# Attention with output weights: in a two-level fp16 kernel, values times output weights before the softmax weighing, from the second image on

## The chip, the core and the metric

The kernel runs on one core of one Trainium2 chip. The core has engines with instruction streams of their own that meet only at semaphores: PE (TensorE, the matmuls), ACT (ScalarE), DVE (VectorE), POOL (GpSimd) and SP (SyncE, which here issues the DMAs). The metric is the device time of one execution in microseconds (us).

## The reference, cut to what matters

```python
# x (8, 32, 32, 256); W_qkv (256, 4*3*256); W_out (4*256, 256); b_out (256)
xf = x.reshape(B, -1, C)                                  # 8 images, N=1024 tokens, C=256
qkv = jnp.einsum('bnc,cd->bnd', xf, W_qkv)
q, k, v = jnp.split(qkv.reshape(B, -1, h, 3 * C), 3, axis=-1)     # h=4 heads of width 256
atten = jnp.einsum('bihd,bjhd->bijh', q, k) * C ** -0.5
atten = jax.nn.softmax(atten, axis=2)
res = jnp.einsum('bijh,bjhd->bihd', atten, v).reshape(B, -1, h * C)
res = jnp.einsum('bnd,dc->bnc', res, W_out) + b_out + xf
```

## The kernel before

**Algebra.** Per head, A = Wq·Wkᵀ and M = Wv·Wout are made once. Scores are (x·A)·xᵀ, and the output of a head is (P·x)·M, where P are the unnormalized exponentials. Every operand of a matmul is split into two fp16 parts (high and low), and each product is three matmuls (high·high, high·low, low·high), so "three" stands behind each count below.

**Units.** k counts image and head (32 in all, `PAIRS`). Each k has two halves of 512 queries, f = 2k + half, and each half has two units, n = 2f + u, of 256 queries in two rows of 128. One unit computes scores of 256 queries against 1024 keys by seven products (a Strassen form): the score products "1", "2", "6", "5", "7", "4", "3" of three 512-column matmuls each, in this order on PE. ACT copies three of them out of PSUM (`copied`), and DVE joins them in `join_11`, `join_22`, `join_21`, `join_12` (`summed`), which also keep the row maximum. Then `bias_of`, the two exponentials of ACT (`exps`: once as the high fp16 part, once in fp32 with the row sum), and `probs_part` on DVE for the low part. SP issues a DMA transpose for each part of each row (`probs_turned`). `join_12`, its bias and the exponentials of row 1 fall into the next unit.

**What is laid between the score products.** In units with u = 0 the queries of the next half are computed, also by seven products (`q_product`, 21 matmuls of 256 columns), with ACT copies `q_run`, DVE joins `q_join`, POOL sums `q_sums`, and the splits `q_part` (ACT) and `q_low` (DVE). Over both units of a half PE weighs: y = xᵀ·Pᵀ of the half two before (`weigh`, 48 matmuls of 512 columns, weights `x_nat`, moving data `probs_t`). Then ACT copies and DVE splits y (`y_part`), PE multiplies it with M (`out_bank`, 24 matmuls of 256 columns, in units with u = 1), and DVE adds the result, times the row's factor, to `x_res` (`add_out`, four instructions at the end of a unit with u = 1; then `join_12` of the same unit follows at the start of the next one).

**Order.** It is written out by hand, one list for each engine; a semaphore count guards each tile. In one half PE runs 90 matmuls of 512 columns (42 scores, 48 weighing) and 45 of 256 (21 queries, 24 output). POOL's `prepare` makes a quarter of the next image ready in each k.

Of the kernel before, what the change touches and what calls it, by code (L numbers as in the profile page):

```python
# [23 lines left out]
PREV_BANKS = (0, 1, 6, 7)  # L24

LAST_Y_BANKS = ((2, 3), (4, 5))
LAST_BANKS = (6, 7, 0, 1)

TOP = 2.0 ** 14
A_TOP = 2.0 ** 12  # L30
X_TOP = 2.0 ** 12
# [12 lines left out]
AS2, AS3, AS4, AS1 = range(4)  # L44

# [6 lines left out]
def attention(nc, x, w_qkv, w_out, b_out, out):  # L52
# [14 lines left out]
    RESULT = 1.0 / (Y_DOWN * X_TOP * TOP)  # L67

    with ExitStack() as ctx:  # L69
# [10 lines left out]
        x_nat = sb("x_nat", [P, 2 * 4, 2, 4, P], F16)  # L80
# [3 lines left out]
        probs_t = sb("probs_t", [P, 2, 2, JT, GROUP], F16)  # L84
# [10 lines left out]
        t_nat = sb("t_nat", [P, 2, 4, P], F16)  # L95
        ident = sb("ident", [P, P], F32)
# [30 lines left out]
        pt32 = probs_t[:].rearrange("p a b j i -> p (a b j i)").bitcast(F32)  # L127
# [14 lines left out]

        seen = {b: m_raw for b in range(SLOTS, B)}
# [10 lines left out]
        def col(i):  # L154
            return cols[:, i:i + 1]

# [61 lines left out]

        last_made = sem("last_made")
        ly_made, ly_high, ly_split = sem("ly_made"), sem("ly_high"), sem("ly_split")  # L220
# [16 lines left out]
        def _(sp):  # L237
# [10 lines left out]
            load_head(0)  # L248
            for h in range(1, HEADS):
                load_head(h)  # L250
# [13 lines left out]
            def turn_tile(f, u, row, half, early):  # L264
# [3 lines left out]
                if u == 0 and row == 0 and not early:  # L268
                    sp.sem_inc(sp_begun, 1)
                    sp.wait_ge(y_made, 2 * (f - 2) + 2)  # L270
                sp.sem_inc(sp_begun, 1)
                for part_ in range(2):
                    if part_:
                        sp.wait_ge(probs_split, 2 * (2 * f + u) + row + 1)
                        sp.sem_inc(sp_begun, 1)
                    sp.dma_start_transpose(probs_t[:, half, part_, :, q * P:(q + 1) * P],
                                           probs_n[:, row, part_, :]).then_inc(probs_turned[row], 16)

            def turn_unit(f, half, u, early):
                for row in range(2):  # L280
                    turn_tile(f, u, row, half, early)

            def turn_quarter(k, i, par):
# [4 lines left out]
                for g in range(2):  # L288
                    dst = x_turn[:, bass.ds(par * 4 + 2 * g, 2), :, :, i * P:(i + 1) * P].rearrange(
                        "p l n c q -> p (l n c) q")  # L290
                    if g == 0:
# [12 lines left out]
            def load(b):  # L304
# [3 lines left out]
                sp.wait_ge(x_loaded, 16 * (b - SLOTS))  # L308
                sp.sem_inc(sp_begun, 1)
# [12 lines left out]
            def turn_pair(k, i, par, first, prep):  # L322
                early = first and k == 0
                if early:

                    sp.wait_ge(a_made, HEADS)
                turn_unit(2 * k, 0, 0, early)
# [4 lines left out]
                turn_unit(2 * k, 0, 1, early)  # L332
                if prep and not early:
                    if first and k == 1:
                        turn_quarter(0, 0, par)
                    else:
                        turn_quarter(k, i, par)
# [3 lines left out]
                turn_unit(2 * k + 1, 1, 0, early)  # L341
# [4 lines left out]
                turn_unit(2 * k + 1, 1, 1, early)  # L346
                if first and k == 1:
                    turn_quarter(k, i, par)

            def turn_image(b, prep, loads):  # L350
                for h in range(HEADS):
                    turn_pair(HEADS * b + h, h, (b + 1) % 2, False, prep)
# [5 lines left out]
            for h in range(HEADS):  # L358
                turn_pair(h, h, 1, True, True)
            with sp.Fori(1, B - SLOTS + 1) as b:  # L360
# [3 lines left out]
            turn_image(B - 1, False, False)  # L364

            base = 1 + GT * 2 * HEADS * (B - 1)
            slot = (B - 1) % SLOTS
            def store_tiles(done, half, q, count):
                sp.wait_ge(added, base + GT * (2 * HEADS - 1) + done)
                t = tile_of(half, q)  # L370
# [3 lines left out]
            store_tiles(0, 0, 0, 2)  # L374
            store_tiles(0, 0, 2, 2)
            store_tiles(2, 1, 0, 2)
            store_tiles(3, 1, 2, 1)
            store_tiles(4, 1, 3, 1)
            sp.wait_ge(stored, 16 * (B - 1 + 5))

        @block.tensor
        def _(pe):
# [15 lines left out]

            def half_product(bank, h, c):
# [1233 lines left out]
```

## Time and profile before

| | us |
|---|---|
| median of 3 runs | 1604.34 (1602.86 to 1604.76) |
| the profiled execution, its time | 1603.29 |
| its span | 1601.5 |
| busy: PE, DVE, ACT, POOL | 1589.5, 1266.3, 1083.1, 506.0 |

The span runs from the first to the last instruction, and 1.8 us of the profiled time lie outside it. A PE that is busy 99% of the span hardly ever waits, but its matmuls overlap in the records: one of 512 columns is drawn 379 ns long and the next starts after some 216 ns. So the price of a matmul is read from the distance between starts, not from its length. The granted clock is at its higher level, 2.4 GHz, in all slices.

### The profile page before, as it was taken

Reading aid. Unit: us, or ns where it says so; the run is one execution under the profiler, and the core shown is the slowest. Engines: PE = TensorE matmul, PEld = TensorE weight load, DVE = VectorE, ACT = ScalarE, POOL = GpSimd, SP = SyncE. Lnnn points to the kernel's source line nnn. Section 1 sums busy time; section 2 is a strip of 40 time slices with the busy share of each in tenths; the row PEclk is TensorE's granted clock in tenths of the full one; section 3 lists DMA queues with packets and bytes.
Section 4 is the critical chain, followed back from the end, with each engine's and each line's share of the span. In section 5 each row is a group of like instructions: output and inputs, shape, how many; then the busy total and the mean of one; then the engine's idle time right before and its main releaser. Section 6 shows DMA issues by size and latency. Waiting matters only on the chain. (4 is left out here: it accounts for less than half of the span.)

```text
span 1601.5 us, 33913 instructions
## 1 busy us (share of the span) xinstructions
PE 1589.5 (99%) x8802; PEld 867.9 (54%) x8802; DVE 1266.3 (79%) x2647; ACT 1083.1 (68%) x1630; POOL 506.0 (32%) x592
## 2 busy tenths in 40 slices
PE   8999999999999999999999999999999999999999
PEld 6455555555555555555555555555555555555556
DVE  6889987878778877778878788787787787777774
ACT  6767666666766766766666667667667667666663
POOL 4275321343322442323433223333223433201010
PEclk9999999999999999999999999999999999999999
DMA  9567755565455564465545655555555554554544
GB/s 253 92 125 140 143 94 99 101 128 118 87 107 120 98 131 85 96 127 105 118 89 98 128 120 101 101 97 111 105 98 98 102 115 92 101 93 82 112 90 88
DMA packets 628275, 175.74 MB, mean 110 GB/s; under 512 B 604560, under 2 KB 627216, under 8 KB 628240
## 3 DMA queue, kind: packets, MB, share of 16 engines
q1 hardware_dynamic: 628240, 175.32, 55.1%
q8 instruction: 17, 0.28, 0.1%
q14 instruction: 18, 0.15, 0.0%
HBM read 16.91 MB, written 8.39 MB: 16 GB/s over the span
## 5 line engine op out<-in xcount | busy, mean ns | idle before, releaser
L520 PE MATMUL ps<-probs_t,x_nat 128*128 128x512 f16 x3024 | 723.3, 379 | 0.0
L432 PE MATMUL ps<-x_turn,q_t 128*128 (+1 forms) x2688 | 643.6, 379 | 2.1 <-DVE q_t L1132 1.1
L1188 DVE TENSOR_TENSOR wqk<-score,wqk 128x1024 f16<-128x1024 f32 x256 | 362.0, 1417 | 141.4 <-ACT score L904 141.1
L520 PEld LDWEIGHTS ps<-probs_t,x_nat 128*128 (+1 forms) x3024 | 295.8, 98 | 318.5
L432 PEld LDWEIGHTS ps<-x_turn,q_t 128*128 128x128 f16 x2688 | 261.7, 98 | 282.3 <-issue 2.5
L900 ACT ACTIVATE wqk<-score,exp_bias,exp_scale 128x1024 f16<-128x1024 f32 x256 | 316.5, 1236 | 132.3 <-DVE exp_bias L1250 132.2
L894 ACT ACTIVATE wqk<-ps 128x512 f32<-128x512 f32 x384 | 225.4, 587 | 244.5 <-PE ps L432 240.0
L904 ACT ACTIVATE score<-score,exp_bias,exp_scale 128x1024 f32<-128x1024 f32 x256 | 314.5, 1229 | 0.0
L1502 POOL TENSOR_TENSOR q_s<-q_s 128x256 f32<-128x256 f32 x63 | 46.6, 740 | 792.8 <-DVE q_s L1164 748.9
L1222 DVE CUSTOM_DVE_ANT_0 score<-wqk,ps 128x512 f32<-128x512 f32 x256 | 175.8, 687 | 112.4 <-ACT wqk L894 67.4
L1222 DVE CUSTOM_DVE_ANT_0 score<-wqk,ps,row_max 128x512 f32<-128x512 f32 x256 | 190.4, 744 | 22.7 <-DVE row_max L1222 20.3
L482 PE MATMUL ps<-wo,y_t 128*128 (+1 forms) x1488 | 182.7, 273 | 0.0
L482 PEld LDWEIGHTS ps<-wo,y_t 128*128 128x128 f16 x1488 | 145.6, 98 | 43.3
L1175 DVE TENSOR_TENSOR q_t<-q_s,q_t 128x768 f16<-128x768 f32 x126 | 147.0, 1167 | 1.4 <-POOL q_t L1513 1.4
L881 ACT ACTIVATE q_s<-ps 128x256 f32<-128x256 f32 x177 | 66.7, 377 | 74.2 <-PE ps L469 74.2
L870 ACT ACTIVATE q_t<-q_s 128x768 f16<-128x768 f32 x118 | 111.2, 942 | 0.0
L1209 DVE SCALAR_TENSOR_TENSOR x_res<-ps,row_fac,x_res 128x256 f32 (+1 forms) x248 | 102.8, 477 | 7.7 <-issue 5.0
L469 PE MATMUL ps<-x_turn,a_c 128*128 (+1 forms) x708 | 106.2, 273 | 1.5 <-DVE q_s L1164 1.5
L1164 DVE SCALAR_TENSOR_TENSOR q_s<-ps,q_s 128x256 f32<-128x256 f32 x236 | 99.4, 421 | 2.0
L886 ACT ACTIVATE y_t<-ps 128x512 f16<-128x512 f32 x126 | 73.8, 585 | 36.0 <-PE ps L520 35.9
L469 PEld LDWEIGHTS ps<-x_turn,a_c 128*128 (+1 forms) x708 | 69.1, 98 | 47.8 <-DVE q_s L1164 2.5
L1505 POOL TENSOR_TENSOR q_s<-q_s 128x256 f32<-128x256 f32 x63 | 46.2, 733 | 149.6 <-DVE q_s L1164 149.6
(137 smaller groups left out, 1038.7 us busy)
## 6 DMA issues: line engine op xcount, KB each, us to landing
probs_t<-wqk SPq DMA_TRANSPOSE x512, 3.1
x_res<-in_x_dram SPq DMA_DIRECT2D x7, 1024.0 KB, 5.6
out_dram<-x_res SPq DMA_DIRECT2D x7, 1024.0 KB, 4.6
wv<-in_x_dram SPq DMA_DIRECT2D x4, 1024.0 KB, 5.9
wqk<-in_L_conv_W_qkv_dram SPq DMA_DIRECT2D x4, 512.0 KB, 7.8
x_res<-in_x_dram SPq DMA_DIRECT2D x2, 512.0 KB, 4.0
wv<-in_L_conv_W_qkv_dram SPq DMA_DIRECT2D x2, 512.0 KB, 5.3
wo<-in_L_conv_W_out_dram SPq DMA_DIRECT2D x1, 1024.0 KB, 7.9
```

Of the source, the lines that this page charges most:

```text
L432: mm = pe.matmul(ps[:, bank, :], q_t[:, half, l, left, u * P:(u + 1) * P], x_blocks(k, g, r, n, c), start=(begin and (l, r) == (0, 0)), st ...
L469: mm = pe.matmul(ps[:, Q_BANK + bank, o * 2 * P:(o + 1) * 2 * P], left[0][:, bass.ds(head + (l * ASIZE + left[1] * P), P)], rhs, start=(na ...
L482: mm = pe.matmul(ps[:, Q_BANK + pair, i * C:(i + 1) * C], y_t[:, l, c, q0:q0 + P], m_w[:, bass.ds(head + (r * ASIZE + c * C), C)], start=f ...
L520: mm = pe.matmul(ps[:, Y_BANK + c, :], lhs, probs_t[:, half_of, r, j, :], start=(j == 0 and (l, r) == (0, 0)), stop=(j == JT - 1 and (l, r ...
L870: act.activation(q_t[:, par, 0, first:end].rearrange("p b q -> p (b q)"), q_s[:, first + 1:end + 1, :].rearrange("p b q -> p (b q)"), ACT. ...
L894: act.activation(part[:, slot, :], ps[:, U_BANK, :], ACT.Copy).then_inc(copied, 1)
L900: act.activation(probs_n[:, row, 0, :], score[:, row, :], ACT.Exp, bias=exp_bias[:, row:row + 1], scale=exp_scale[:, half:half + 1]).then_ ...
L904: act.activation(score[:, row, :], score[:, row, :], ACT.Exp, bias=exp_bias[:, row:row + 1], scale=exp_scale[:, half:half + 1], accum_out= ...
L1175: dve.tensor_tensor(q_t[:, par, 1, first:end].rearrange("p b q -> p (b q)"), q_s[:, first + 1:end + 1, :].rearrange("p b q -> p (b q)"), q ...
L1188: dve.tensor_tensor(probs_n[:, row, 1, :], score[:, row, :], probs_n[:, row, 0, :], ALU.subtract).then_inc(probs_split, 1)
L1209: dve.scalar_tensor_tensor(out=dst, in0=ps[:, Q_BANK + pair_, i * C:(i + 1) * C], scalar=row_fac[:, half, q:q + 1], in1=dst, op0=ALU.mult, ...
L1222: dve.tensor_tensor_reduce(score[:, row, keys * BANK:(keys + 1) * BANK], part[:, slot, :], ps[:, bank, :], 1.0, start, ALU.add, ALU.max, r ...
```

## The change

From the last unit of k = 4 (the first head of image 1) on, the order of the two products is turned round: x·M is made first, for keys, and P weighs it directly.

- `v_product` multiplies 128 + 128 keys of the next heads' image with the M of two heads at once, by seven products of three 256-column matmuls, in units with u = 1. The result ("merged" values) goes the way of the queries: `v_run` (3 ACT copies), `v_join` (4 DVE joins), `v_part` (ACT, 1024 elements), `v_low` (DVE, 1024 elements).
- `weigh_rows` replaces `weigh`, and `out_bank` and `y_part` go away: weights are now the turned probabilities of one 128-row tile (`unit_t`), moving data the 256 merged output columns, 48 matmuls of 256 columns in each unit, for the unit two before. PSUM bank `Y_BANK + u` gets the output rows themselves.
- `add_unit` (two DVE instructions for each unit) takes the place of `add_out`. In a unit with u = 0 it stands after the second `probs_part`; in a unit with u = 1 at the very end, behind the joins "22" and "21" of the value product. PE's weighing of unit n waits for `added >= 2n - 5`, the adds of unit n - 4 from the same bank; DVE makes them in its unit n - 1.
- The first merged values (10 tiles) are made plainly, in `begin_merging`: six 512-column matmuls a tile in two alternating banks, an ACT copy and a DVE split for each. POOL also combines M for the seven products (`m_combine`), with `mc_part` on ACT and DVE.
- Start and end are written anew: the first blocks and products stand in another order, head 3's weights are turned ahead of the first unit, and the end weighs two units of 48 matmuls and has no output product.
- PE's loop now runs over two images with head and parity fixed in the text, so fewer matmuls need registers.

The core of the diff:

```diff
+            def v_product(par, h, half, name):
+                bank, o, combined, block_, (t, n, c) = STEP_TABLE[name]
+                next_par, next_h = (par, 2) if h < 2 else (1 - par, 0)
+                i = 2 * (h % 2) + half
+                weights = (m_c if combined else m_w).rearrange("p (l h b q) -> p l h b q", l=2, h=HEADS, b=4)
                 for l, r in parts():
...
+            def weigh_rows(h, u, begin, end, turned):
+                at = (h // 2) * VSIZE + (h % 2) * C
+                for m in range(begin, end):
+                    row, j = m // 24, m % 24 // 3
+                    l, r = parts()[m % 3]
                     n, i = j // 4, j % 4
...
+                    if m % 24 == 0:
+                        pe.wait_ge(probs_turned[row], turned)
+                    mm = pe.matmul(ps[:, Y_BANK + u, row * C:(row + 1) * C], unit_t[:, u, l, j, row * P:(row + 1) * P],
+                                   merged[:, at + ((r * 4 + i) * 2 + n) * (2 * C):at + ((r * 4 + i) * 2 + n) * (2 * C) + C],
+                                   start=(m == 0), stop=(m % 24 == 23), skip_group_check=True)
...
+            def merged_unit(b, par, h, half, u, own, before, last_image):
...
+                score_product(par, half, u, "1", U_BANK, A11, (0, 0, 0), True)
+                pe.wait_ge(summed, 4 * (n - 1) + SUM["11"])
+                score_product(par, half, u, "2", C_BANK, A12, (0, 0, 1), True)
...
+                pe.wait_ge(added, 2 * n - 5)
+                pe.wait_ge(v_split, 8 * b + (1 + (4 * (of // 2) if h or half else -4)))
+                weigh_rows(of, u, 0, 6, 32 * (n - 1))
...
+                weigh_rows(of, u, 39, 48, None).then_inc(weighed, 1)
+                if own is not None:
+                    pe.wait_ge(qu_copied, 3 * own + COPY["u2"])
+                    product("7")
+                    product("4")
+                pe.wait_ge(summed, 4 * n + SUM["22"])
+                score_product(par, half, u, "3", B_BANK, S4, (0, 1, 1), False)
...
+            def add_unit(k_of, half, u, w):
+                dve.wait_ge(weighed, w + 1)
+                dve.wait_ge(fac_ready, 2 * k_of + half + 1)
+                dve.wait_ge(added, 1 + 2 * w)
+                for row in range(2):
...
+            def merged_unit(k, half, u, own, before):
+                f = 2 * k + half
+                n = 2 * f + u
...
+                if u == 0:
+                    row_inverses(f - 1, 1 - half)
+                    row_factors(k_of, f - 1, 1 - half)
+                    add_unit(k - 1, half, 1, n - 3)
+                join_11(n)
+                if own is not None:
+                    join_step(own, "11")
...
+                bias_of(n, half, 0, "21")
+                if own is not None:
+                    join_step(own, "22")
+                    join_step(own, "21")
+                if u == 1:
+                    add_unit(k_of, 1 - half, 0, n - 3)
```

Below is the end of a unit with u = 1 in DVE's list, in the loop of the kernel before: `join_21` (L1222 with its accumulator row), `bias_of` (L1250), four adds (L1209).

```order
L1222 ISA score,row_max<-wqk,ps,row_max 128x512 [waits summed]
L1222 ISA row_max 128x1
L1249 REGISTER_ALU
L1250 TENSOR_SCALAR exp_bias<-row_max,neg_scale 128x1 [waits summed]
L1204 ISA [waits fac_ready,out_made]
L1209 ISA [waits added]
L1209 SCALAR_TENSOR_TENSOR x_res<-ps,row_fac,x_res 128x256
```

The same place in the changed kernel: `bias_of` is L1613, the joins "22" and "21" of the values are L1484 (they write v_s, which lies in `y_t`), the adds L1527, and L1585 is `join_12`, with which the next unit begins.

```order
L1613 TENSOR_SCALAR exp_bias<-row_max,neg_scale 128x1 [waits summed]
L1478 REGISTER_ALU
L1483 ISA [waits qu_copied]
L1484 SCALAR_TENSOR_TENSOR y_t<-ps,y_t 128x256 [waits qp_made]
L1481 ISA
L1484 SCALAR_TENSOR_TENSOR y_t<-ps,y_t 128x256 [waits q_joined]
L1522 REGISTER_ALU [waits weighed]
L1523 ISA [waits fac_ready]
L1527 ISA [waits added]
L1527 SCALAR_TENSOR_TENSOR x_res<-ps,row_fac,x_res 128x256
L1527 ISA
L1527 SCALAR_TENSOR_TENSOR x_res<-ps,row_fac,x_res 128x256
```

Before, the adds stood behind the bias alone; now two joins that wait for the value product stand ahead of them.

PE's list of the changed kernel where a unit with u = 1 ends and one with u = 0 begins: the rest of score product "3", then "1" and "2" (all L498), then the first six weighing matmuls (L607). Ahead of these rows stand the value products "7" and "4", six matmuls.

```order
L498 MATMUL ps<-x_turn,q_t 128x512 x2
L945 ISA [waits qs_split]
L498 MATMUL ps<-x_turn,q_t 128x512 [waits copied]
L498 MATMUL ps<-x_turn,q_t 128x512 x2
L947 ISA
L498 MATMUL ps<-x_turn,q_t 128x512 [waits summed]
L498 MATMUL ps<-x_turn,q_t 128x512 x2
L951 ISA
L952 REGISTER_ALU [waits added]
L606 REGISTER_ALU [waits v_split]
L607 MATMUL ps<-pv 128x256 [waits probs_turned0]
L607 MATMUL ps<-pv 128x256 x5
```

In the kernel before, a unit with u = 1 ended in twelve output matmuls (L482), and `added` was first asked for by the query products, which stood behind the weighing:

```order
L520 MATMUL ps<-probs_t,x_nat 128x512
L743 REGISTER_ALU
L482 MATMUL ps<-wo,y_t 128x256 [waits q_joined]
L482 MATMUL ps<-wo,y_t 128x256 x11
L749 ISA
L432 MATMUL ps<-x_turn,q_t 128x512 [waits summed]
```

So the wait for the adds moved forward to the first matmul behind score product "2".

## Rows read from the trace of the kernel before

**Rows 1.** The page: the span and the busy time of each engine.

```profile
span 1601.5 us, 33913 instructions
PE 1589.5 (99%) x8802; PEld 867.9 (54%) x8802; DVE 1266.3 (79%) x2647; ACT 1083.1 (68%) x1630; POOL 506.0 (32%) x592
```

**Rows 2.** Timeline of PE from 849.5 us: start, length, what, count.

```profile
849.80 2.11 PE L520 MATMUL ps<-probs_t,x_nat 128*128 128x512 f16 x9
...
858.88 0.49 PE L469 MATMUL ps<-x_turn,a_c 128*128 x3
...
865.69 1.47 PE L482 MATMUL ps<-wo,y_t 128*128 x12
867.00 1.46 PE L520 MATMUL ps<-probs_t,x_nat 128*128 128x512 f16 x6
...
874.14 0.59 PE L520 MATMUL ps<-probs_t,x_nat 128*128 128x512 f16 x2
```

**Rows 3.** Groups by line and shape, whole span: busy us, mean ns, idle before.

```profile
L520 PE MATMUL ps<-probs_t,x_nat 128*128 128x512 f16 x3024 | 723.3, 379 | 0.0
...
L482 PEld LDWEIGHTS ps<-wo,y_t 128*128 128x128 f16 x1488 | 145.6, 98 | 43.3
...
L1182 DVE SCALAR_TENSOR_TENSOR y_t<-ps,y_t 128x512 f16<-128x512 f32 x126 | 85.7, 680 | 0.2 <-ACT y_t L886 0.2
L1175 DVE TENSOR_TENSOR q_t<-q_s,q_t 128x1024 f16<-128x1024 f32 x63 | 79.0, 1254 | 0.0
L886 ACT ACTIVATE y_t<-ps 128x512 f16<-128x512 f32 x126 | 73.8, 585 | 36.0 <-PE ps L520 35.9
...
L870 ACT ACTIVATE q_t<-q_s 128x1024 f16<-128x1024 f32 x59 | 61.8, 1048 | 0.0
```

**Rows 4.** Timeline of ACT in the same half.

```profile
857.21 0.60 ACT L894 ACTIVATE wqk<-ps 128x512 f32<-128x512 f32 x1 [2.07 <-PE ps L432]
...
859.41 0.38 ACT L881 ACTIVATE q_s<-ps 128x256 f32<-128x256 f32 x1 [0.92 <-PE ps L469]
...
866.51 0.84 ACT L870 ACTIVATE q_t<-q_s 128x768 f16<-128x768 f32 x1
```

**Rows 5.** Timeline of DVE around two half ends and inside one.

```profile
847.34 0.21 DVE L1250 TENSOR_SCALAR exp_bias<-row_max,neg_scale 128x1 f32<-128x1 f32 x1
847.66 1.66 DVE L1209 SCALAR_TENSOR_TENSOR x_res<-ps,row_fac,x_res 128x256 f32 x4
...
858.00 0.69 DVE L1222 CUSTOM_DVE_ANT_0 score<-wqk,ps 128x512 f32<-128x512 f32 x1 [1.36 <-ACT wqk L894]
...
860.23 0.88 DVE L1164 SCALAR_TENSOR_TENSOR q_s<-ps,q_s 128x256 f32<-128x256 f32 x2
862.85 1.22 DVE L1188 TENSOR_TENSOR wqk<-score,wqk 128x1024 f16<-128x1024 f32 x1 [0.81 <-ACT score L904]
...
866.16 1.62 DVE L1188 TENSOR_TENSOR wqk<-score,wqk 128x1024 f16<-128x1024 f32 x1 [1.16 <-ACT score L904]
...
872.08 1.66 DVE L1209 SCALAR_TENSOR_TENSOR x_res<-ps,row_fac,x_res 128x256 f32 x4 [0.18 <-issue]
```

**Rows 6.** Timeline of POOL in the same half.

```profile
866.65 1.18 POOL L1543 COPY pool_scale<-x_scale 128x1 f32 x1
```

**Rows 7.** Timeline of DVE at the end.

```profile
1581.45 0.68 DVE L1182 SCALAR_TENSOR_TENSOR y_t<-ps,y_t 128x512 f16<-128x512 f32 x1
...
1597.31 0.42 DVE L1453 SCALAR_TENSOR_TENSOR y_t<-ps,y_t 128x256 f16<-128x256 f32 x1 [2.49 <-ACT y_t L1031]
```

**Rows 8.** Timeline of PE at the end.

```profile
1575.71 0.81 PE L432 MATMUL ps<-x_turn,q_t 128*128 128x512 f16 x3
...
1582.29 1.47 PE L491 MATMUL ps<-wo,y_t 128*128 128x256 f16 x12 [0.58 <-DVE y_t L1182]
...
1597.79 0.83 PE L491 MATMUL ps<-wo,y_t 128*128 128x256 f16 x6 [0.28 <-DVE y_t L1453]
```

**Rows 9.** Timeline of PE at the first score product.

```profile
23.36 1.46 PE L432 MATMUL ps<-x_turn,q_t 128*128 128x512 f16 x6 [0.92 <-DVE q_t L1132]
24.65 1.04 PE L386 MATMUL ps<-ident,wqk 128*128 128x128 f32 x8
```

More of the change, by code:

```diff
@@ L757, in _, with merged_pair @@
+            def merged_pair(b, par, h, last_image):
+                for half in range(2):
+                    for u in range(2):
+                        own = step_of(HEADS * b + h, half, u)
+                        merged_unit(b, par, h, half, u, own, own - 1, last_image)
             for k in range(HEADS):
@@ new lines, in _ @@
+            pe.wait_ge(mc_split, HEADS)
+            for h in range(1, HEADS):
+                merged_pair(1, 1, h, False)
+            with pe.Fori(1, B // 2 - 1) as m:
+                for par in range(2):
+                    for h in range(HEADS):
+                        merged_pair(2 * m + par, par, h, False)
+            for h in range(HEADS):
+                merged_pair(B - 2, 0, h, False)
+            for h in range(2):
+                merged_pair(B - 1, 1, h, True)
+            for k, half, u, own, before in LAST_UNITS:
+                merged_unit(B - 1, 1, k % HEADS, half, u, own, before, True)
@@ L1007, in unit @@
                     c_part(*split_in[at])
+                if not first_image and not half:
+                    if u == 0:
+                        act.wait_ge(maxima_taken, 12)
+                    mc_part(u)
                 exps(n, half, u, 0)
@@ L1027, in _ @@
[L1027 to L1033 removed]
+            for half, u in ((0, 0), (0, 1), (1, 0)):
+                unit(FIRST_MERGED, half, u, False, False)
@@ L1035, in _ @@
+            begin_merging()
+            with act.Fori(FIRST_MERGED + 1, PAIRS - 2) as k:
+                merged_pair(k)
+            for k, half, u, own, before in LAST_UNITS:
+                merged_unit(k, half, u, own, before)
+            exps(4 * PAIRS - 1, 1, 1, 1)
         @block.vector
@@ L1394, in unit @@
                     add_out(k - 1, f - 2, half, 1)
+                if not first_image and (half or u):
+                    mc_part(half)
                 if at == (0, 0, 0):
@@ L1426, in _, with merged_pair @@
+            def merged_pair(k):
+                for half in range(2):
+                    for u in range(2):
+                        own = step_of(k, half, u)
+                        merged_unit(k, half, u, own, own - 1)
             for k in range(HEADS):
                 pair(k, True, False)
-            with dve.Fori(HEADS, PAIRS - 1) as k:
-                pair(k, False, False)
-            pair(PAIRS - 1, False, True)
-            f = 2 * PAIRS
-            finish_unit(2 * f - 1, 1)
-            probs_part(2 * f - 1, 0)
@@ new lines, in _ @@
+            for k, half, u, own, before in LAST_UNITS:
+                merged_unit(k, half, u, own, before)
+            n = 4 * PAIRS
+            finish_unit(n - 1, 1)
+            probs_part(n - 1, 0)
+            add_unit(PAIRS - 1, 0, 1, n - 3)
+            probs_part(n - 1, 1)
+            row_inverses(2 * PAIRS - 1, 1)
+            row_factors(PAIRS - 1, 2 * PAIRS - 1, 1)
+            add_unit(PAIRS - 1, 1, 0, n - 2)
+            dve.wait_ge(fac_ready, 2 * PAIRS)
+            dve.wait_ge(added, 2 * n - 1)
```

762 lines of the change are left out of this document (513 added, 249 removed).

## The prediction, made before the changed kernel ran

> **What bounds the kernel now.** First the page's busy shares [rows 1]: PE 99%, DVE 79%, ACT 68%. The reader is to see that no other engine can be the bound, and that whatever makes PE's list shorter counts only if PE still does not wait. Second, PE's timeline of one half [rows 2]: the weighing group at 849.80 us and the same group at 874.14 us lie 24.34 us apart, with no idle bracket between them. Third, the price of a matmul, by distances: twelve output matmuls of 256 columns start at 865.69 and the next group at 867.00, 1.31 us, so 0.1092 us each. The half has 90 matmuls of 512 and 45 of 256 columns, so (24.34 - 45 x 0.1092) / 90 = 0.2158 us for one of 512. The sum of PE's list is the half; PE waits for nobody in it.
>
> **The sum on PE.** In a half of the changed kernel stand 42 matmuls of 512 columns and 138 of 256 (21 queries, 21 values, 96 weighing): 42 x 0.2158 + 138 x 0.1092 = 24.13 us, 0.21 less than before. That is small because the product of 24 x 256 columns becomes one of 21 x 256, while the 48 wide weighing matmuls become 96 narrow ones at 0.0026 us more a pair. Over the whole program: the wide weighing goes from 3024 [rows 3] to 384, and 60 wide ones for plain tiles come in, 2580 fewer at 0.2158 = 556.8 us. Of the narrow ones 1296 output matmuls go (1488 [rows 3] down to 192) and the last 144 (lines 491 and 502); in come 112 units x 48 = 5376 and 51 value steps x 21 = 1071, 5007 more at 0.1092 = 546.8 us. **PE's list: -10.0 us.**
>
> The narrow price carries most of this. Here weights are loaded for each matmul, 98 ns by the record [rows 3], and must be hidden under 109 ns. The output matmuls did just that, new weights for each 256 columns, at 0.1092 [rows 2], so I take it unchanged. The Trainium skill (TensorE: Matmul & The Clock Gate, Back-to-back issue gap) says that the spacing is set by both the load and the matmul, and gives a sustained 131 ns at 512 columns and 81 ns at 128; by its figures the wide matmuls would be much cheaper than two narrow ones, and the change would lose. The rows differ: 216 ns at 512 columns, so the trace decides.
>
> **ACT and DVE.** A half loses two ACT copies of y (0.585 each) and two DVE splits (0.680), and gains three ACT copies of 0.38 [rows 4], one ACT split (1.05), four DVE joins (0.42 each, from the pair of 0.88 [rows 5]) and one DVE split (1.25) [rows 3]: ACT +1.0, DVE +1.6 us. With 79% and 68% busy both stay below PE. The DMA transposes are as many as before. So the question is only order.
>
> **The new wait.** In each half PE's weighing of the unit with u = 0 waits for adds that DVE makes last in the unit before, behind the joins "22" and "21" of the value product. I count from the first matmul of value product "7", time 0, which both sides share.
> - PE's side: "7" and "4" are 6 x 0.1092, score products "3", "1", "2" are 9 x 0.2158: it wants to weigh at 2.60 us.
> - DVE's side: ACT's copy starts 0.53 after the first of the three matmuls (858.88 [rows 2] to 859.41 [rows 4]) and lasts 0.38; DVE starts behind ACT by between 0.04 (as ACT started behind PE at 859.41, the last matmul having ended at 858.88 + 0.49 [rows 2, 4]) and 0.19 (858.00 against 857.21 + 0.60 [rows 4, 5]), and I take 0.14, nearer to the row of the same two engines; "22" to "21" 0.46 (0.88 - 0.42 [rows 5]); "21" to the first add 0.32 (847.34 to 847.66) to 0.40 (872.08, with 0.18 of issue), as the same waits and register steps stood behind the bias: 0.36; first add to second 0.39 (1.66 for four, the last one 0.48 long) and the second 0.48 [rows 5]; then PE: 0.06 (1597.79 behind 1597.73) to 0.16 (1582.29 behind 1582.13) [rows 7, 8]. Two more waits stand behind the one for the adds, so 0.15.
> - Sum: 0.53 + 0.38 + 0.14 + 0.46 + 0.36 + 0.39 + 0.48 + 0.15 = 2.89. PE waits 0.29 us; with all low ends 0.06, with all high ends 0.39.
>
> ACT has the copy free in time: its queue's work ahead (copy u3, copy of "6", `q_part`) ends some 0.3 before. Behind the waiting matmul stand all of PE's list, and through it everything, so the wait moves the half: 24.13 + 0.29 = 24.42, 0.08 more than before. It stands in the halves f = 11 to 60: **50 x 0.29 = +14.5 us**. In the last three pairs there are no value steps, but PE's list between score "7" and the weighing is shorter too (4.2 us against some 4.7 for u3's copy, two joins, bias and adds): 3 x 0.5 = **+1.5**.
>
> **The unit that begins merging.** Ten plain tiles in two banks: six wide matmuls 1.30, 0.16 until the last one is out (379 - 216 ns), copy 0.585, split 0.680 [rows 3], and some 0.24 for three handovers make 2.96 us from one tile to the next in its bank, 1.48 a tile against 1.30: eight tiles, 1.5 us. The first copy queues on ACT behind two exponentials and `q_part`, which now ends some 6.6 us into the unit (866.51 + 0.84 [rows 4], in a unit begun at 860.2, less the copy that then follows later), so tile 2 starts at about 8.0 where PE's list had it at 4.2: 3.8 less the part that the pipeline would lose anyway, 3.3. At its end DVE makes two `mc_part` (0.7 each) ahead of `join_12`, and PE waits for both: about 2.1. **+6.9 us**; I allow 4 to 10.
>
> **Start and end.** The 0.92 us that PE waited for q_t at 23.36 [rows 9] now covers the turning of head 3's weights, which stood right behind it (24.65, eight matmuls, 0.87): **-1.0 us**. At the end, before, from 1575.71 to the last matmul about 22.9 us pass [rows 8] with 20.9 of work and 1.2 of waits besides the tail. Afterwards 96 narrow matmuls are left (their price is in the list), but the first must wait for adds that DVE makes behind its last joins, about 1.8 us: **+0.6**.
>
> **Sum:** -10.0 + 14.5 + 1.5 + 6.9 - 1.0 + 0.6 = +12.5 us on the profiled 1603.29: 1615.8. The median of the runs shown lies 1.05 above that execution, within their spread; I say 1616.
>
> **Rivals.**
> 1. *The adds come in time.* If DVE's side takes 2.60 or less (the low ends nearly give it), nothing waits in the half: -10.0 + 6.9 - 1.0 + 0.6 = -3.5, 1600 us, the other side of no change by a hair. For it: each handover is a bound taken near its high end. Against: it needs 0.29 of 2.89 to vanish, at fixed durations. It decides early: a wait under 0.21 already makes the halves shorter than before, but the whole program is no slower only under 0.04. 0.15.
> 2. *A second chain in the u = 0 unit.* There the adds stand ahead of `join_11` and query join "11", for which product "6" waits. From value "7" it runs over adds, `join_12`, bias, two exponentials of row 1, second `probs_part`, factors, two adds, two joins: about 10.3 us against PE's 10.4 plus the 0.29. `probs_part` lasts 1.22 or, while POOL works, 1.62 [rows 5, 6], and POOL's `prepare` falls there in every second half; both stretched, PE waits up to 0.4 more in 25 halves: 1626. 0.13.
> 3. *The narrow matmuls are dearer.* If loading turned probabilities cannot hide, say 0.12 instead of 0.1092 for 96 a half: +1.0 a half, 1670. That is the skill's rule above (same page and section) as a mechanism; the rows speak against it. 0.02.
> 4. *The opening unit costs little* (2 us) *and the wait is near 0.15*: 1604, no change. 0.08.
>
> **How the numbers follow.** The forecast has 0.62, its own range being 1610 to 1621 (the wait 0.2 to 0.37, the opening unit 4 to 10). No change means within 0.2%, 3.2 us, which is what this kernel's measurement can tell: 1601 to 1607.5. Rival 1 lies at its edge: I give it 0.10 to faster and 0.05 to same; adding rival 4, faster 0.11, same 0.12, slower 0.77. The range takes in rival 4 and most of rival 2: 1603 to 1624.
>
> **What would show it.** Right: PE's timeline has an idle bracket of 0.2 to 0.4 us before line 607 once in each half, put down to DVE's add in line 1527, and halves 24.4 apart; PE's share falls to about 98%; narrow matmuls at 0.109; one gap of several us near 230 us. Wrong: no such bracket and halves of 24.13 (rival 1); a second bracket before line 541, put down to the join in line 1484, in every second half (rival 2); narrow matmuls farther apart (rival 3). The forecast fails above all if the handovers between ACT, DVE and PE are shorter than the rows that I took.

## The result, and the profile after

The changed kernel takes **1628.11 us** (median of five, 1627.03 to 1631.23) against 1604.76 for the kernel before on the same chip (five, 1602.86 to 1605.81): ratio 1.0153, 95% interval 1.0142 to 1.0165. The forecast was 1616 with 1603 to 1624: the sign is right, the size is not, since 12.5 us were forecast and 23.4 came, and the time lies above the range. The profiled execution took 1631.23.

The page of the changed kernel, the lines that answer to [rows 1] (the last one is the queue of instruction fetches; it moved 17 packets and 0.28 MB before):

```profile
span 1629.4 us, 36070 instructions
...
PE 1598.2 (98%) x11229; PEld 1100.7 (68%) x11229; DVE 1331.3 (82%) x2802; ACT 1134.3 (70%) x1734; POOL 546.0 (34%) x612
...
q8 instruction: 94, 1.54, 0.4%
```

PE's share fell from 99 to 98% of a longer span, DVE and ACT did a few per cent more. So PE is still the bound, and it waits. For whom, the view of PE's waits says (line waited at, releaser: us in total, times, longest):

```profile
PE ps L541 <- DVE q_s L1484: 5.9, 18, 1.1
PE ps L607 <- DVE x_res L1527: 5.3, 24, 1.1
...
PE ps L498 <- issue: 2.3, 1, 2.3
PE ps L588 <- DVE pv L1508: 2.2, 1, 2.2
...
PE ps L498 <- DVE wv L1516: 1.6, 1, 1.6
PE ps L498 <- DVE q_t L1538: 1.2, 2, 1.0
PE ps L498 <- DVE cols L1373: 0.9, 1, 0.9
```

The names are right, the sizes too small: a matmul is drawn to its modelled end, which lies up to 0.16 us behind the start of the next one when nothing waits, and short waits vanish in that. So the waits below are counted from start to start, as what lies between two matmuls beyond 216 ns (512 columns) or 109 ns (256 columns). PE's timeline of one half shows both kinds (start, length, engine, line, operation, count, idle before and releaser):

```profile
862.73 0.49 PE L574 MATMUL ps<-wv,x_turn 128*128 128x256 f16 x3
...
863.38 2.11 PE L498 MATMUL ps<-x_turn,q_t 128*128 128x512 f16 x9
865.67 0.83 PE L607 MATMUL ps<-pv 128*128 128x256 f16 x6 [0.18 <-DVE x_res L1527]
...
869.92 2.46 PE L607 MATMUL ps<-pv 128*128 128x256 f16 x21
872.21 1.46 PE L498 MATMUL ps<-x_turn,q_t 128*128 128x512 f16 x6
873.83 0.83 PE L541 MATMUL ps<-x_turn,a_c 128*128 128x256 f16 x6 [0.16 <-DVE q_s L1484]
```

Nine score matmuls from 863.38 on are 1.94 us of work, and the weighing begins 2.29 later: a wait of 0.35. Six from 872.21 on are 1.30, and product "6" begins 1.62 later: 0.32. The weighing itself costs what was said: 21 narrow matmuls in 2.29 us, 0.109 each.

Summed in this way over the whole trace, after less before:

| where | forecast | measured |
|---|---|---|
| PE's list (first to last matmul less all gaps of over 30 ns: 1585.5 to 1578.0) | -10.0 | -7.5 |
| before line 607, once in each of 50 halves (mean 0.28) | +14.5 | +13.9 |
| before line 541, product "6", 23 times, in every second half (mean 0.34) | none (rival 2: 10) | +7.8 |
| opening unit: two tiles late 3.4, tile cycle 0.9, `mc_part` 1.8 | +6.9 | +6.1 |
| opening unit: matmuls at half clock | none | +1.7 |
| two waits ahead of it, at 210.6 and 244.3 us | none | +1.8 |
| one stop at 835.4 us with half clock behind it | none | +3.5 |
| start | -1.0 | -1.6 |
| end and last pairs | +2.1 | +2.4 |
| sum | +12.5 | +28.1 |

Two rows need a word. The start's -1.6 counts gaps alone: fourteen small fp32 products there (L457, from 8.8 us) come some 213 ns apart, at a granted clock of 0.60 between 8 and 12 us, where the kernel before has 109 at 1.00 (L386). That is 1.5 us, and it stands in the row of PE's list; at 150 us the changed kernel is only 0.2 ahead. And of the 50 gaps before line 607, the one at 840.6 us (0.21) is a matmul at half clock behind the stop, not a wait.

The sum belongs to the profiled executions, whose spans differ by 27.9 us; the medians differ by 23.4. The profiled execution of the changed kernel lies 3.1 above its median, as single ones differ in the half-clock stretches and in the wait for the first DMA.

**VectorE in the same half**, the rows that answer to [rows 5]:

```profile
863.77 0.88 DVE L1484 SCALAR_TENSOR_TENSOR y_t<-ps,y_t 128x256 f32<-128x256 f32 x2 [0.38 <-ACT y_t L1127]
864.57 0.87 DVE L1527 SCALAR_TENSOR_TENSOR x_res<-ps,row_fac,x_res 128x256 f32 x2
865.36 0.74 DVE L1585 CUSTOM_DVE_ANT_0 score<-wqk,ps,row_max 128x512 f32<-128x512 f32 x1
...
866.27 1.46 DVE L1538 TENSOR_TENSOR q_t<-q_s,q_t 128x1024 f16<-128x1024 f32 x1
867.66 2.18 DVE L1551 TENSOR_TENSOR wqk<-score,wqk 128x1024 f16<-128x1024 f32 x1
869.76 0.41 DVE L1484 SCALAR_TENSOR_TENSOR y_t<-ps,y_t 128x256 f32<-128x256 f32 x1
870.09 1.21 DVE L1551 TENSOR_TENSOR wqk<-score,wqk 128x1024 f16<-128x1024 f32 x1
...
871.96 0.88 DVE L1527 SCALAR_TENSOR_TENSOR x_res<-ps,row_fac,x_res 128x256 f32 x2 [0.20 <-DVE row_fac L1560]
872.75 0.68 DVE L1585 CUSTOM_DVE_ANT_0 score<-wqk,ps 128x512 f32<-128x512 f32 x1
...
873.35 0.42 DVE L1484 SCALAR_TENSOR_TENSOR q_s<-ps,q_s 128x256 f32<-128x256 f32 x1
```

There are two things to see. The chain to the first adds is the forecast one: value product "7" at 862.73, ScalarE's copy 863.25 to 863.63, joins from 863.77, adds 864.57 to 865.44, PE at 865.67: 2.94 us against 2.89. And from 863.77 on the timeline of VectorE's queue has no idle bracket but the 0.20 for the factors, until query join "11" at 873.35 has been made, for which PE stands. Beside this, on GpSimd (timeline of the same stretch):

```profile
866.05 0.61 POOL L2007 CAST x_quarter<-stage 128x512 f16<-128x512 f32 x1
866.74 2.02 POOL L2010 TENSOR_TENSOR x_quarter<-stage,x_quarter 128x512 f16<-128x512 f32 x1
```

### The profile page after: what moved, and what is told of

It is laid out like the page before. It is cut to its first block and busy times, and to the rows that moved or that the text cites. A ratio compares the mean times of both kernels' runs of the same rounds, so it can differ in the third digit from the quotient of the medians.

```text
span 1629.4 us, 36070 instructions
## 1 busy us (share of the span) xinstructions
PE 1598.2 (98%) x11229; PEld 1100.7 (68%) x11229; DVE 1331.3 (82%) x2802; ACT 1134.3 (70%) x1734; POOL 546.0 (34%) x612
## 5 line engine op out<-in xcount | busy, mean ns | idle before, releaser
L607 PE MATMUL ps<-pv 128*128 128x256 f16 x5328 | 653.2, 273 | 6.8 <-DVE x_res L1527 5.3
L498 PE MATMUL ps<-x_turn,q_t 128*128 128x512 f16 x2688 | 645.2, 380 | 7.3 <-issue 2.3
L607 PEld LDWEIGHTS ps<-pv 128*128 128x128 f16 x5328 | 517.2, 98 | 128.3 <-issue 20.8
L1551 DVE TENSOR_TENSOR wqk<-score,wqk 128x1024 f16<-128x1024 f32 x256 | 345.6, 1350 | 130.6 <-ACT score L1172 130.2
L498 PEld LDWEIGHTS ps<-x_turn,q_t 128*128 128x128 f16 x2688 | 261.4, 98 | 254.5 <-issue 6.5
L1928 POOL TENSOR_TENSOR q_s<-q_s 128x256 f32<-128x256 f32 x63 | 47.0, 746 | 848.8 <-DVE q_s L1484 807.8
L1585 DVE CUSTOM_DVE_ANT_0 score<-wqk,ps,row_max 128x512 f32<-128x512 f32 x256 | 190.8, 745 | 25.3 <-DVE row_max L1585 18.8
L1585 DVE CUSTOM_DVE_ANT_0 score<-wqk,ps 128x512 f32<-128x512 f32 x256 | 174.7, 683 | 42.8 <-DVE wqk L1551 21.4
L1538 DVE TENSOR_TENSOR q_t<-q_s,q_t 128x768 f16<-128x768 f32 x126 | 157.2, 1247 | 1.4 <-POOL q_t L1939 1.4
L541 PE MATMUL ps<-x_turn,a_c 128*128 128x256 f16 x708 | 106.5, 273 | 6.4 <-DVE q_s L1484 5.9
L1527 DVE SCALAR_TENSOR_TENSOR x_res<-ps,row_fac,x_res 128x256 f32 (+1 forms) x222 | 97.0, 479 | 12.9 <-DVE row_fac L1560 12.8
L1484 DVE SCALAR_TENSOR_TENSOR y_t<-ps,y_t 128x256 f32<-128x256 f32 x204 | 85.9, 421 | 25.7 <-ACT y_t L1127 22.0
L1484 DVE SCALAR_TENSOR_TENSOR q_s<-ps,q_s 128x256 f32<-128x256 f32 x236 | 99.5, 422 | 3.6 <-ACT q_s L1118 1.1
L1931 POOL TENSOR_TENSOR q_s<-q_s 128x256 f32<-128x256 f32 x63 | 46.4, 736 | 149.7 <-DVE q_s L1484 149.7
L1935 POOL TENSOR_TENSOR q_s<-q_s 128x256 f32<-128x256 f32 x63 | 93.1, 1478 | 4.9
L574 PE MATMUL ps<-wv,x_turn 128*128 128x256 f16 x612 | 91.8, 273 | 0.0
L541 PEld LDWEIGHTS ps<-x_turn,a_c 128*128 128x128 f16 x708 | 67.0, 98 | 36.5 <-DVE q_s L1484 19.8
```

The lines of the kernel that those rows point to most:

```text
L498: mm = pe.matmul(ps[:, bank, :], q_t[:, half, l, left, u * P:(u + 1) * P], x_blocks(par, g, r, n, c), start=(begin and (l, r) == (0, 0)), ...
L541: mm = pe.matmul(ps[:, Q_BANK + bank, o * 2 * P:(o + 1) * 2 * P], left[0][:, at:at + P], rhs, start=(name in ("1", "5") and (l, r) == (0, ...
L607: mm = pe.matmul(ps[:, Y_BANK + u, row * C:(row + 1) * C], unit_t[:, u, l, j, row * P:(row + 1) * P], merged[:, at + ((r * 4 + i) * 2 + n) ...
L1484: dve.scalar_tensor_tensor(out=blocks[:, out_, :], in0=ps[:, Q_BANK + bank, o * 2 * P:(o + 1) * 2 * P], scalar=down, in1=blocks[:, run, :] ...
L1527: dve.scalar_tensor_tensor(out=dst, in0=ps[:, Y_BANK + u, row * C:(row + 1) * C], scalar=row_fac[:, half, u + 2 * row:u + 2 * row + 1], in ...
L1538: dve.tensor_tensor(q_t[:, par, 1, first:end].rearrange("p b q -> p (b q)"), q_s[:, first + 1:end + 1, :].rearrange("p b q -> p (b q)"), q ...
```

## The experiments

Two theories stood at the start. **T**: both waits hang on one VectorE chain that begins at the value join, so moving the adds cures both. **R**: the wait before line 607 comes from the adds' place, the one before product "6" from a cause of its own. All diffs are against the changed kernel. Times are medians, ratios are to the kernel before (1603.3 to 1603.4 us beside these runs).

**1. The first adds earlier** (u=1 unit, between join "12" and the second `probs_part`).

```
@@ merged_unit, VectorE
                     (q_join if u else v_join)(before, "12")
+                if u == 1:
+                    add_unit(k_of, 1 - half, 0, n - 3)
                 probs_part(n - 1, 1)
...
-                if u == 1:
-                    add_unit(k_of, 1 - half, 0, n - 3)
```

> Only the place of the first adds is changed: in the u=1 unit VectorE does them between join 12 and the second probs_part, and no longer behind both. Theory T (one VectorE chain, begun by value join 22 in the u=1 unit, makes both waits: that before the first weighing product, line 607, and in every second half that before query product 6, line 541): the products of the u=0 units find the adds done and the chain starts earlier, so both waits go, 15.2 and 8.9 us: 1628 - 24 = 1604 us. What it may cost is the second probs_part, 0.96 us later, whose transfers have the rest of the unit to land. Rival R (the wait before line 607 comes from the adds' place, that before product 6 from its own cause, GpSimd's preparation that slows the joins and probs_part in every second half): only the first goes: 1628 - 15 = 1613 us, with the waits at line 541 as they were.

1615.81 us, ratio 1.0079 [1.0062, 1.0095]. The waits before line 607 fell from 13.9 us to 0.2, those before product "6" did not fall: 9.2 us in 23, against 7.8. T is refuted; R said 1613. Why so little was won before product "6", the half shown here tells, in which this wait is 0.22, against 0.32 in the changed kernel. Counted from "7", PE is ready for "6" 0.35 us sooner, as it no longer waits for adds. VectorE begins `join_12` 0.7 sooner, but reaches query join "11" only 0.44 sooner, since its operations now lie longer beside GpSimd's. VectorE's timeline of this kernel, and then GpSimd's:

```profile
855.16 1.64 DVE L1538 TENSOR_TENSOR q_t<-q_s,q_t 128x1024 f16<-128x1024 f32 x1
856.73 1.62 DVE L1551 TENSOR_TENSOR wqk<-score,wqk 128x1024 f16<-128x1024 f32 x1
...
858.61 1.84 DVE L1551 TENSOR_TENSOR wqk<-score,wqk 128x1024 f16<-128x1024 f32 x1
```

```profile
855.66 1.61 POOL L2006 CAST x_quarter<-stage 128x512 f16<-128x512 f32 x1
857.35 2.02 POOL L2009 TENSOR_TENSOR x_quarter<-stage,x_quarter 128x512 f16<-128x512 f32 x1
```

`q_low` and the two `probs_part` take 5.10 us together, 4.85 in the changed kernel. On average over the 23 halves it is 5.28 against 4.79.

**2. The second adds later** (u=0 unit, behind `join_11` and query join "11").

```
@@ merged_unit, VectorE
                     row_factors(k_of, f - 1, 1 - half)
-                    add_unit(k - 1, half, 1, n - 3)
                 join_11(n)
                 if own is not None:
                     join_step(own, "11")
+                if u == 0:
+                    add_unit(k - 1, half, 1, n - 3)
```

> Only the place of the second adds is changed: in the u=0 unit VectorE does them behind join 11 and query join 11, no longer ahead of them. T: the chain to product 6 gets shorter by the two adds (0.96 us), so the waits at line 541 go, 8.9 us, and those before line 607 stay: 1628 - 9 = 1619 us. R, as far as it holds GpSimd alone to be the cause: adds of 0.96 us are more than the wait in any case (0.15 to 0.61 each), so a result of 1619 does not tell R from T by itself; what tells them apart is whether the waits before line 607, which T has on the same chain a unit later, grow by what is taken away here (R: no; T: no either while the adds still end before the next value product, but then the wait for them shows at line 574 or 607 of the u=1 unit). A rival of its own: the adds, now later, hold back the next unit's value product, and the time stays at 1628.

1621.62 us, ratio 1.0107 [1.0090, 1.0123]. The 23 waits before product "6" are gone, those before line 607 stand unchanged (13.9 us in 50). PE's waits at line 541 by the view of waits, changed kernel 5.9 us, here only the two that the kernel before had as well:

```profile
PE ps L541 <- DVE q_s L1484: 1.5, 2, 1.0
```

**3. One more operation ahead of the first adds.**

```
@@ merged_unit, VectorE
                 if u == 1:
+                    dve.tensor_reduce(idle[:], bias[:], AX.X, ALU.max)
                     add_unit(k_of, 1 - half, 0, n - 3)
```

> One more operation on VectorE, a maximum over 256 columns (about 0.38 us by half of the 0.68 that 512 columns take), stands right ahead of the first adds in every u=1 unit from image 1 on; its result is not used. T: the wait before line 607 has no slack left, so each of its 50 grows by the whole operation, and product 6, which is counted from the same point, waits no longer than before: 1628 + 50 x 0.38 = 1647 us. R (something else than VectorE's own queue ends the wait, such as ScalarE's eviction or the factors): part of the 0.38 is swallowed, and the time is between 1628 and 1640 us.

1639.18 us, ratio 1.0227 [1.0210, 1.0244], 11.1 more than the changed kernel. T said 1647, and by the time alone the result lies in R's range. The trace decides. VectorE's timeline:

```profile
864.92 0.41 DVE L1853 TENSOR_REDUCE idle<-bias 128x1 f32<-128x256 f32 x1
865.25 0.87 DVE L1528 SCALAR_TENSOR_TENSOR x_res<-ps,row_fac,x_res 128x256 f32 x2
```

It occupies the queue for 0.33 us, from its start to the start of the adds, and the waits before line 607 grew by 0.29 each (13.9 to 28.4 us). So nearly the whole operation is passed on, which speaks for T here: that chain has no slack, as forecast. The other 3.5 us by which 14.5 differ from 11.1 were given back before product "6", whose waits fell from 7.8 to 3.8: with VectorE 0.3 later, less of `q_low` lies beside GpSimd, and the three operations take 4.61 us on average over the 23 halves, 0.18 less. T had that wait unchanged, which was wrong.

**4. GpSimd's last two operations later.**

```
@@ prepare, GpSimd
                 if merging:
+                    pool.wait_ge(fac_ready, 2 * k + 1)
+                    pool.sem_inc(pool_begun, 1)
                     hi, lo = (x_quarter[:, l].rearrange("p b q -> p (b q)") for l in range(2))
```

The second new line only counts on a semaphore that nobody waits for.

> Only GpSimd changes: the last two operations of each of its preparations (the high and low halves of x_quarter, 2.6 us together) wait until VectorE has made the row factors of the second half, and so no longer run beside VectorE's q_low and first probs_part, but behind them, in time in which GpSimd was idle. T' (what the first runs leave: the wait before product 6 comes in every second half because GpSimd's preparation, which runs beside q_low and probs_part there, stretches these two; the adds ahead of it only add to the queue): q_low and probs_part of the u=0 unit get back to about 1.2 us each, the 23 or so waits at line 541 go (8.9 us), those before line 607 stay: 1628 - 9 = 1619 us. Rival T (the queue behind the waited-for adds is enough by itself, GpSimd's overlap only shifts it): the waits at line 541 stay, 1628 us.

1620.35 us, ratio 1.0099 [1.0084, 1.0114]: the waits before product "6" are gone in all 23 halves, those before line 607 stay (13.6). VectorE's timeline in the same place, and then GpSimd's:

```profile
859.63 1.22 DVE L1538 TENSOR_TENSOR q_t<-q_s,q_t 128x1024 f16<-128x1024 f32 x1
860.76 1.22 DVE L1551 TENSOR_TENSOR wqk<-score,wqk 128x1024 f16<-128x1024 f32 x1
```

```profile
864.17 0.61 POOL L2009 CAST x_quarter<-stage 128x512 f16<-128x512 f32 x1 [4.72 <-DVE row_fac L1560]
864.86 1.16 POOL L2012 TENSOR_TENSOR x_quarter<-stage,x_quarter 128x512 f16<-128x512 f32 x1
```

No instruction was taken from any engine. `q_low` went from 1.46 to 1.22 us, the first `probs_part` from 2.18 to 1.22, and GpSimd's own subtraction from 2.02 to 1.16. The three VectorE operations take 3.66 us together here, against 4.79 in the changed kernel, on average over the 23 halves. So the wait before product "6" needs two things, the two adds in VectorE's queue (experiment 2 takes these away) and the overlap with GpSimd (this one takes that away). Either cure is enough.

**5. Both moves of the adds** (diffs 1 and 2 together).

> Both moves of the first call: the first adds between join 12 and the second probs_part of the u=1 unit, and the second adds behind join 11 and query join 11 of the u=0 unit. If the two waits are separate, as those runs say (the one before line 607 went with the first move alone, the one before product 6 with the second alone), both go: 1628 - 15.2 - 8.9 = 1604 us. If they share one cause that either move only pushes on, less than the sum is won: 1609 to 1615 us, with new waits for the adds at line 607 of the other unit.

1607.44 us, ratio 1.0021 [1.0012, 1.0031]: both kinds of wait are gone. The forecast was 1604; of 24.1 us that the two terms promised, 20.7 came.

**6. TensorE's loop over pairs of images written out.**

```
@@ TensorE
-            with pe.Fori(1, B // 2 - 1) as m:
+            for m in range(1, B // 2 - 1):
                 for par in range(2):
```

> Only TensorE's loop over pairs of images is written out, so that its queue no longer branches back once in the middle of the run. T: the 2.5 us in which TensorE waits for nothing the trace shows at that branch, and the 1.3 us of matmuls at half clock behind it, go: 1628 - 3.8 = 1624 us. Rival: instructions that are fetched in a straight line stall as long, or elsewhere, and the time stays at 1628 us.

1623.47 us, ratio 1.0124 [1.0107, 1.0141]. In the changed kernel PE's timeline has this place, in which it waits for nobody:

```profile
835.00 0.81 PE L498 MATMUL ps<-x_turn,q_t 128*128 128x512 f16 x3
838.14 2.70 PE L498 MATMUL ps<-x_turn,q_t 128*128 128x512 f16 x6 [2.33 <-issue]
```

It is where the loop over pairs comes round to its second turn. Here it is gone, with the half-clock matmuls behind it (six in 2.70 us, where six take 1.46 elsewhere). All eight kernels of this study that have the loop, the changed one among them, stop there for 2.3 to 2.9 us (and those of experiments 4 and 7 once more, 3 us later, for 1.2 and 1.4); the three without it do not. The kernel before, whose loop body is one k, has no gap of over 30 ns between 320 and 1430 us.

The waits before line 607 fell as well, from 13.9 to 10.5 us, and the traces say where. The changed kernel outside its loop, VectorE's two adds and then PE's weighing:

```profile
416.86 0.87 DVE L1527 SCALAR_TENSOR_TENSOR x_res<-ps,row_fac,x_res 128x256 f32 x2
```

```profile
417.79 0.83 PE L607 MATMUL ps<-pv 128*128 128x256 f16 x6
```

Here 0.06 us pass from the end of the adds to PE, in the half shown above 0.23 (865.44 to 865.67). It is 0.06 in the 18 halves outside the loop, 0.14 to 0.26 in those within it, and 0.06 in all 50 halves once the loop is written out. So the mean wait is 0.21 outside and 0.32 inside, and 3.4 us of the 13.9 belong to the loop. That PE works out there in registers what it waits for would fit, but is not shown. The medians fell by 4.6 us, less than the 3.5 and 3.4 together; the profiled execution of the changed kernel was 3.1 above its own median.

**7. Three banks for the opening tiles.**

```
@@ v_plain and its readers (PE, ACT, DVE); PE's waits, one old output product and ACT's q_part moved to suit
-ps[:, Q_BANK + t % 2, :]
+ps[:, PLAIN_BANKS[t % 3], :]
+PLAIN_BANKS = (Q_BANK, Y_BANK, Q_BANK + 1)
```

> Only the opening unit changes: the ten plain tiles of V go through three PSUM banks in turn in place of two, ScalarE's query part stands behind the first two tiles, and the first weighing product ahead of both banks of the last plain output. Theory: TensorE's waits before the tiles (5.95 us in all with the half-clock stretch of 1.9 us that they bring about) shrink to the first of them, and its clock does not fall: 1628 - 4 = 1624 us. Rival: the tiles are bound by the evictions of ScalarE and VectorE, not by the banks, so the wait only moves to the end of the opening unit: 1627 to 1628 us.

1625.41 us, ratio 1.0135 [1.0119, 1.0150]. The changed kernel's timeline, and then this one's:

```profile
254.98 1.46 PE L588 MATMUL ps<-wo,x_turn 128*128 128x512 f16 x6
257.35 1.47 PE L588 MATMUL ps<-wo,x_turn 128*128 128x512 f16 x6 [0.91 <-DVE q_s L1484]
261.01 1.58 PE L588 MATMUL ps<-wo,x_turn 128*128 128x512 f16 x4 [2.19 <-DVE pv L1508]
```

```profile
254.06 4.05 PE L589 MATMUL ps<-wo,x_turn 128*128 128x512 f16 x18
259.37 2.98 PE L589 MATMUL ps<-wo,x_turn 128*128 128x512 f16 x13 [1.26 <-DVE pv L1512]
```

The tiles' gaps went from 4.3 us to 1.4, the half-clock stretch is gone too, and the time fell by 2.7.

**8. GpSimd's combinations of the output weights narrowed.**

```
@@ m_combine, GpSimd
-                pool.tensor_tensor(dst, m_w[:, o:o + CT * C], ...
+                pool.tensor_tensor(dst[:, 0:8], m_w[:, o:o + 8], ...
-                combine_left(dst, dst, mc_summed, 5 * i + 1)
+                combine_left(dst, dst, mc_summed, 5 * i + 1, 8)
```

> What is left out: GpSimd's combinations of the output weights (five operations for each of four heads) are made over 8 columns in place of 128 or 512, so most of the combined weights are wrong. It is meant for three waits before the merged stage: at 210.6 us (1.1 us; VectorE's probs_part took 2.19 us beside the first of these combinations, 1.21 in the kernel before), at 244.3 us (1.1 us; q_low took 2.02 beside x_quarter's split) and in the opening unit. Theory: combinations on GpSimd stretch VectorE's operations on two operands in SBUF; without them probs_part takes 1.21 us again and the wait at 210.6 us goes; the one at 244.3 us stays, since x_quarter's operations are not touched: 1628 - 1.1 = 1627 us. Rival: the wait at 210.6 us comes from the order of the operations on VectorE and stays.

1627.99 us, ratio 1.0150 [1.0134, 1.0165]. This kernel leaves most of the combined weights unmade. The total can't tell 1 us. The traces can: VectorE at that place in the changed kernel and here,

```profile
208.45 2.19 DVE L1551 TENSOR_TENSOR wqk<-score,wqk 128x1024 f16<-128x1024 f32 x1
```

```profile
207.62 1.24 DVE L1551 TENSOR_TENSOR wqk<-score,wqk 128x1024 f16<-128x1024 f32 x1
```

and the gap on PE behind it fell from 1.09 to 0.14 us (0.12 in the kernel before). The one at 244.3 us stayed, 1.12; where GpSimd's x_quarter operations wait (experiments 4 and 10), it is 0.32 and 0.33. VectorE's queue ahead of that wait, in the changed kernel:

```profile
240.99 1.59 DVE L1516 TENSOR_TENSOR wv<-wqk,wv 128x512 f16<-128x512 f32 x1
...
243.41 2.02 DVE L1538 TENSOR_TENSOR q_t<-q_s,q_t 128x1024 f16<-128x1024 f32 x1
```

The first is an `mc_part`, new in this place; the later ones, at 253.90 and 292.69 us, take 0.68. So two things meet here, the new operation in the queue and the stretched `q_low`.

**9 and 10. All together.** Experiment 9 has the diffs 1, 2, 6 and 7, and PE waits for `mc_part` at head 2, where the second half of it is first needed. Experiment 10 is the same with diff 4 in place of diff 2.

> All together: both moves of the adds, the written-out loop over pairs of images, three banks for the opening tiles, and the wait for the split combinations of the output weights moved from head 1 to head 2, where the first of them is read. If the terms add up: 1628 - 15.2 - 8.9 (both waits) - 4.6 (loop) - 4 (opening tiles) - 1.7 (wait for the split) = 1594 us, under the kernel before (1603 to 1605). Rival: with TensorE's waits gone something that was hidden behind them (transposes of the probabilities, ScalarE) ends the units: 1600 us or more.

> As the kernel with all changes together (1598.4 us), but the wait before product 6 is treated on GpSimd (x_quarter's operations behind the row factors) and the second adds stay where the change put them. If the overlap with GpSimd and the adds are two halves of one cause, either cure is enough: 1598 us, within 1 us of that kernel. Rival: with the first adds moved ahead, q_low and probs_part lie closer to GpSimd's other operations, part of the overlap stays, and with it a part of the 8.9 us: 1601 to 1605 us.

Experiment 9: 1598.39 us, ratio 0.9967 [0.9955, 0.9980]. Experiment 10: **1596.60 us**, ratio 0.9954 [0.9941, 0.9968]. Both beat the kernel before, the second by 6.8 us. Experiment 9 misses the 1594 that the terms promised by 4.4 us, and lies between that and its rival's 1600; experiment 10 came out 1.4 below its 1598, and the wait at 244.3 us is 0.8 shorter in it. PE's timeline of one half of experiment 10:

```profile
842.71 0.82 PE L608 MATMUL ps<-pv 128*128 128x256 f16 x6
...
866.84 0.82 PE L608 MATMUL ps<-pv 128*128 128x256 f16 x6
```

From 842.71 to 866.84 lie 24.13 us, the half that the sum on PE gave, against 24.34 before [rows 2].

## Why the prediction was wrong

**Right: PE's list.** 24.13 us a half was forecast and is there once nothing waits. In the changed kernel's own trace the list looks 2.5 us larger than forecast: 1.5 of it are the fp32 products at half clock at the start, the rest lies in gaps of under 30 ns. In experiment 10, counted alike, it is about 1575, some 10.5 less than before. The dear narrow matmul (rival 3) did not come: 0.109 as in [rows 2]. So the rule of the Trainium skill (TensorE: Matmul & The Clock Gate, Back-to-back issue gap) that spoke against the change did not hold here: 216 ns at 512 columns, not 131.

**Right, in part by luck: the wait for the adds.** 0.29 forecast, 0.28 measured, 50 times; chain 2.89 against 2.94 in the half shown. Experiment 1 (gone without it) and experiment 3 (slope 0.29 for 0.33) show that it is this chain. But 0.28 is a mean of 0.21 outside PE's loop and 0.32 inside. The last handover, from the adds to PE, was taken at 0.15 and is 0.06 outside; with 0.06 the sum gives 0.20 and 10 us in place of 14.5. That the term came out is owed to the loop, which the prediction did not price. End and tile waits were within 1 us of their terms each; so was the start by its gaps.

**Wrong step 1: the second chain was made a rival.** It stood at 1626 with 0.13, as something that happens or does not, and above the range's end of 1624. It came with the forecast, 7.8 us. The step that failed is its price, "about 10.3 us against PE's 10.4 plus the 0.29". It led over ScalarE's two exponentials, and the stretch of `probs_part` was put on top, as a "both". ScalarE's timeline of the same half:

```profile
863.25 0.38 ACT L1127 ACTIVATE y_t<-ps 128x256 f32<-128x256 f32 x1 [0.31 <-PE ps L574]
...
867.62 1.23 ACT L1172 ACTIVATE score<-score,exp_bias,exp_scale 128x1024 f32<-128x1024 f32 x1
```

Those exponentials and the reading of their sum are done at 868.9, while the second `probs_part` starts at 870.09: its way leads over VectorE's own queue, `q_low` 1.46 and the first `probs_part` 2.18, which were not in the sum. From "7" at 862.73 to PE at 873.83 are 11.10 us. That first `probs_part` was known at 1.62 beside GpSimd [rows 5]; it is 2.18 in this half, where its first 1.1 us lie beside GpSimd's subtraction, and 1.82 on average in the 23 halves. What counts is the three together, 4.79 against 3.66 with GpSimd out of the way.

**Wrong step 2: PE's loop was not priced.** The change writes PE's code out over two images, and its turn costs 2.5 us of stop and 1.0 of half clock; the slower handover within the loop is worth 3.4 more, hidden in the term that came out right. The loop is in the code. The fetch queue's 94 packets, against 17 before, do not tell the cause by themselves: without the loop there are still 88.

**Wrong step 3: the new work ahead of the opening unit was costed as free.** `m_combine` runs in GpSimd's idle time, but stretches a VectorE operation by 0.98 us (1.21 to 2.19) that PE then waits for. At 243 us the operations for `x_quarter` run beside `q_low` and stretch it from 1.23 to 2.02, where those for `x_nat` waited for PE until 251, and an `mc_part` of 1.59 us stands ahead of it on VectorE. Together this makes 1.8 us in two places.

**Missed: the clock in the opening unit.** The waits of its tiles were 4.3 us against 4.8 forecast, but PE's matmuls then ran at the lower of the two clock levels for seven gaps, 427 ns apart, +1.7 us.

Together these are 7.8 + 3.5 + 1.8 + 1.7 = 14.8 of the 15.6 us by which the traces differ from the forecast.

## What to carry to other kernels

Where a wait is placed at the end of a chain, price every other chain that shares its engine in the same stretch, and first by that engine's own queue: what stands ahead of the instruction and how long each takes beside the neighbour's work. A rival that does not exclude the forecast is a term of the sum. An engine with idle time was no free place here for operations on SBUF beside those of the engine on the path, and PE's long loop body had a price, at its one turn and in each wait within it. A term that comes out right as a mean should be looked at stretch by stretch before it is called right.

## What the runs showed of the hardware that was not expected

- Operations on two SBUF operands of VectorE and GpSimd stretch each other: `probs_part` (128x1024) 1.22 us alone and 1.62 to 2.18 beside GpSimd, GpSimd's subtraction of 128x512 1.16 alone and 2.02 beside VectorE, its cast of 128x512 0.61 alone and 1.61 beside `q_low` (experiment 1). Moving GpSimd's by 4.7 us, with nothing else changed, was worth 7.8 us (experiment 4).
- TensorE stops for 2.3 to 2.9 us where a loop of two images' instructions begins again, in eight kernels, and within that loop takes 0.14 to 0.26 us from the adds' end to its next matmul, 0.06 outside.
- The clock does not follow a wait alone. The windows of 250 to 300 us of the changed kernel and of experiment 3 (busy time of PE, PEld, DVE, ACT and POOL, then the granted clock of PE, DMA share, GB/s), which have the same two waits of 0.91 and 2.19 us before the tiles:

```profile
250.00:300.00 50.00, 44.93 (x288) 27.76 (x286) 27.26 (x55) 24.30 (x40) 9.00 (x14) 0.97 0.32 51
```

```profile
250.00:300.00 50.00, 44.92 (x301) 28.62 (x300) 29.71 (x61) 24.74 (x40) 9.00 (x14) 1.00 0.32 56
```

In the first the level fell from 2.4 to 1.2 GHz for some microseconds, in the second it did not. What decides between them stays open.
